# Bringing the row maxima into the queries of a cross attention by products and ACT copies, in a decoder layer on eight cores

**Profile.** How to read it: one execution, slowest core, us unless ns; L and a number is a source line. 1 busy time by engine, 2 the same in 40 slices (tenths; PEclk the granted TensorE clock), 3 DMA queues, 4 the chain that set the end, 5 groups by cost and what they waited for, 6 DMA issues and landing times.

```text
span 277.4 us, 5783 instructions; the slowest of 8 cores (274.5 to 277.4 us)
## 1 busy us (share of the span) xinstructions
PE 242.2 (87%) x2324; PEld 174.0 (63%) x2324; DVE 153.0 (55%) x359; ACT 135.3 (49%) x267; POOL 68.6 (25%) x101
## 2 busy tenths in 40 slices
PE   1699999997879858879789799998977999999995
PEld 1276665676768646534355476676645764799995
DVE  0532248526873354498768968877840004275355
ACT  3032223485972243344485477668454770475231
POOL 6000330133140210024059700000569300009300
PEclk9999999999999999999999999999997999999999
DMA  5999970000002999999354040030032500000001
GB/s 134 246 311 257 280 204 0 2 0 2 0 0 61 137 132 133 130 135 117 105 137 116 2 116 2 0 119 0 4 107 85 156 2 0 0 2 0 2 0 38
DMA packets 18792, 22.73 MB, mean 82 GB/s; under 512 B 2411, under 2 KB 15404, under 8 KB 18766
## 3 DMA queue, kind: packets, MB, share of 16 engines
q1 hardware_dynamic: 18766, 22.37, 36.7%
HBM read 16.24 MB, written 0.26 MB: 60 GB/s over the span
## 4 chain that ended last, share of the span: by engine, by line
PE 63%; DVE 19%; issue 5%; DMA 4%; POOL 4%; ACT 3%; SPq 1%; DVEq 0%; ACTq 0%
PE psum L559 13%; PE psum L754 8%; PE psum L675 7%; PE psum L564 7%; PE psum L736 7%; PE psum L718 6%; PE psum L655 5%; DVE copied L1117 4%; DVE xmax L1113 3%; PE psum L586 3%; PE psum L645 2%; DMA X<-in_x 2%; DMA QS<-mT 2%; DVE PA L1030 2%; DVE ks_wq L1075 2%
## 5 line engine op out<-in xcount | busy, mean ns | idle before, releaser
L925 ACT ACTIVATE PX<-psum 128x1024 f32<-128x1024 f32 (+1 forms) x52 | 53.3, 1025 | 28.2 <-PE psum L736 27.7
L1113 DVE TENSOR_REDUCE xmax<-psum 128x1 f32<-128x448 f32 (+1 forms) x104 | 53.2, 557 | 14.3 <-PE psum L718 13.5
L1287 POOL TENSOR_TENSOR w3p<-w,w3p 128x512 fp32r<-128x512 f32 (+1 forms) x30 | 31.7, 1088 | 29.6 <-ACT w3p L943 29.1
L754 PE MATMUL psum<-PX,Vc 128*17 128x128 f32 (+1 forms) x896 | 35.2, 279 | 1.0 <-ACT PX L925 0.5
L675 PE MATMUL psum<-ks_made 128*128 128x512 f32 (+2 forms) x56 | 26.5, 632 | 3.0 <-DMA ks_made<-in_wT_v 2.5
L754 PEld LDWEIGHTS psum<-PX,Vc 128*17 128x17 f32 (+1 forms) x896 | 20.1, 97 | 10.4 <-issue 6.4
L559 PE MATMUL psum<-XT,w3p 128*128 128x256 f32 x192 | 24.2, 283 | 0.3 <-issue 0.3
L559 PEld LDWEIGHTS psum<-XT,w3p 128*128 128x128 f32 x192 | 23.4, 191 | 0.8 <-issue 0.8
L718 PE MATMUL psum<-ks_made,QS 112*128 112x448 bf16 x64 | 18.9, 337 | 1.5 <-ACT copied L918 0.7
L718 PE MATMUL psum<-ks_wq,QS 112*128 112x448 bf16 x64 | 18.8, 338 | 1.5 <-DVE xmax L1113 1.4
L586 PE MATMUL psum<-identb 128*128 128x512 bf16 x72 | 18.8, 379 | 0.0
(11 more groups left out here) (161 smaller groups left out, 386.3 us busy)
## 6 DMA issues: line engine op xcount, KB each, us to landing
ks_made<-kp SPq DMA_DIRECT2D x14, 200.1 KB, 8.6
ks_wq<-kp SPq DMA_DIRECT2D x14, 200.1 KB, 18.1
ks_wq<-in_L_attn_Wq SPq DMA_DIRECT2D x4, 512.0 KB, 10.9
wo<-in_L_attn_Wo SPq DMA_DIRECT2D x1, 2048.0 KB, 12.0
w<-in_L_ffn_Wg SPq DMA_DIRECT2D x8, 256.0 KB, 3.0
w<-in_L_ffn_Wu SPq DMA_DIRECT2D x8, 256.0 KB, 3.6
w<-in_L_ffn_Wd SPq DMA_DIRECT2D x8, 256.0 KB, 4.6
ctxk<-in_ctx SPq DMA_DIRECT2D x1, 768.0 KB, 12.7
```

What stands on the lines that cost most here:

```text
L754: mm = pe.matmul(OBv[32 * r:32 * r + VW, v // (MIX + 1), gg * P:(gg + 1) * P], Vc[0:kn, v, HH * half + h, :], PX[0:kn, s % XP_RING, gg, r ...
L925: act.activation(PX[0:kn, s % XP_RING, :, :], psum[0:kn, b:b + 2, :], ACT.Exp, scale=float(XD) ** -0.5).then_inc(done, 1)
L1113: dve.tensor_reduce(xmax[:, ph, h, c:c + 1], src[:, 0:MAX_CHUNKS[c][1]], X_AXIS, ALU.max).then_inc(done, 1)
L1287: ins = pool.tensor_tensor(w3p[ex][:, 1, j, f, :], w3[:, ex % W_RAW, j, f, :], w3p[ex][:, 0, j, f, :].bitcast(F32), ALU.subtract)
```

**Timings so far.**

- time, median of 3 runs: 280.89 us (280.29 to 281.66)
- the profiled execution: its own time: 279.19 us
- its span, slowest core: 277.4 us (cores 274.5 to 277.4)
- TensorE busy: 242.2 us, 87%
- VectorE (DVE) busy: 153.0 us, 55%
- ScalarE (ACT) busy: 135.3 us, 49%
- GpSimd (POOL) busy: 68.6 us, 25%
- chain that ended last: PE 63%, DVE 19%, issue 5%, DMA 4%, POOL 4%, ACT 3%
- of it, DMA into QS from mT: 2%

**Task.**

```python
scale = 1.0 / sqrt(16)
q = rms_norm(linear(x, q_w, q_b), norm_q_w).reshape(B, L, 16, 16)
k = rms_norm(linear(ctx_txt, k_w, k_b), norm_k_w).reshape(B, -1, 16, 16)
k_img = rms_norm(linear(ctx_img, k_img_w, k_img_b), norm_k_img_w).reshape(B, -1, 16, 16)
def attention(q, k, v):
    scores = einsum('bqhd,bkhd->bhqk', q, k) * scale
    probs = softmax(scores, axis=-1)
    return einsum('bhqk,bkhd->bqhd', probs, v)
out = attention(q, k_img, v_img) + attention(q, k, v)
```

**Modification.** The maxima of one phase are reduced and negated by one DVE instruction straight into two new columns of `qparts`, the bf16 tile that holds the split queries with the query on the partition. `mpost` is now two steps of four products each: columns 96 to 113 of `qparts` (the last query part and the two maxima) are the stationary side, the identity the moving one, and ACT copies the 18 rows of four heads from PSUM into QS. The transpose, the DVE copy to `mT` and the DMA are gone. Of the `warm` products around the first `mpost`, 13 and 8 become 6 and 4. The rest of the diff renames views and shapes.

```diff
...
+TOPROW = XD * (NPART - 1)
...
-    ev += [("mred", 0), ("warm", 4, 13), ("mpost", 0), ("warm", 4, 8), ("qr", 1), ("wd", 0), ("wd", 1), ("wrd",), ("xb", 0), ("xb", 1)]
+    ev += [("mred", 0), ("warm", 4, 6), ("mpost", 0, 0), ("mpost", 0, 1), ("warm", 4, 4), ("qr", 1), ("wd", 0), ("wd", 1), ("wrd",), ("xb", 0), ("xb", 1)]
...
-        end[s1] += [("mpost", ph)]
+        end[s1] += [("mpost", ph, i) for i in range(2)]
...
-        qparts = sb("qparts", [P, NT, NH, NPART, XD], BF16)
+        qparts = sb("qparts", [P, NT, NH, XROWS], BF16)
+        qpart = qparts[:, :, :, 0:KROWS].rearrange("p u h (i d) -> p u h i d", d=XD)
-        xmax = sb("xmax", [P, NPH, HH, NCHK])
-        mtop = sb("mtop", [P, 2, HH])
-        mneg = sb("mneg", [P, 2 * HH])
-        mT = sb("mT", [2 * HH, P], BF16)
+        xmax = sb("xmax", [P, NPH, HH, 2, NCHK - 1])
...
-            kind = qparts[0:2, :, :, :, :].rearrange("p u h i d -> p (u h i d)")[:, 0:NKEY]
+            kind = qparts[0:2, :, :, :].rearrange("p u h n -> p (u h n)")[:, 0:NKEY]
...
-        mneg_ready, m_rows = sem("mneg_ready"), sem("m_rows")
+        mneg_ready = sem("mneg_ready")
...
-                elif kind_ == "mpost":
-                    wait_read(sp, *e)
-                    half, qt = PHASES[arg[0]]
-                    sp.dma_start(QS[KROWS:XROWS, 2 * half:2 * half + 2, :, qt * P:(qt + 1) * P].rearrange("p g h n -> p (g h) n"),
-                                 mT[:, :]).then_inc(m_rows, 16)
                 elif kind_ == "wrd":
...
-                        mm = pe.matmul(dst[0:KROWS, h * P:(h + 1) * P], qparts[:, u, 4 * g + h, :, :].rearrange("p i d -> p (i d)"),
-                                       identb[:, :], start=True, stop=True)
+                        mm = pe.matmul(dst[0:KROWS, h * P:(h + 1) * P], qparts[:, u, 4 * g + h, 0:KROWS], identb[:, :], start=True, stop=True)
                 elif kind_ == "mx":
...
                 elif kind_ == "mpost":
+                    half, qt = PHASES[arg[0]]
-                    pe.transpose(dst[0:2 * HH, 0:P], mneg[:, :], ident[:, :]).then_inc(done, 1)
+                    for h in range(4):
+                        mm = pe.matmul(dst[TOPROW:XROWS, h * P:(h + 1) * P], qparts[:, qt, HH * half + 4 * arg[1] + h, TOPROW:XROWS], identb[:, :],
+                                       start=True, stop=True, tile_position=(0, TOPROW))
+                    mm.then_inc(done, 1)
                 elif kind_ == "st":
...
-                        pe.wait_ge(m_rows, 16 * (ph + 1))
+                        wait_all_read(pe, [("mpost", ph, i) for i in range(2)])
...
-                        act.activation(qparts[:, u, :, s0 + 1:s1, :],
-                                       qparts[:, u, :, s0:s0 + 1, :].to_broadcast([P, NH, s1 - s0 - 1, XD]), ACT.Copy).then_inc(q_copied, 1)
+                        act.activation(qpart[:, u, :, s0 + 1:s1, :],
+                                       qpart[:, u, :, s0:s0 + 1, :].to_broadcast([P, NH, s1 - s0 - 1, XD]), ACT.Copy).then_inc(q_copied, 1)
                 elif kind_ == "qx":
...
+                elif kind_ == "mpost":
+                    half, qt = PHASES[arg[0]]
+                    wait_full(act, *e)
+                    act.activation(QS[TOPROW:XROWS, 2 * half + arg[1], :, qt * P:(qt + 1) * P],
+                                   src[TOPROW:XROWS, :].rearrange("p (h n) -> p h n", h=4), ACT.Copy).then_inc(done, 1)
                 elif kind_ == "st":
...
-            dve.memset(xmax[:, :, :, :], NO_SCORE).then_inc(sums_cleared, 1)
+            dve.memset(xmax[:, :, :, :, :], NO_SCORE).then_inc(sums_cleared, 1)
...
-                    part = [qparts[:, u, :, s0, :] for s0, _ in QSLOT]
+                    part = [qpart[:, u, :, s0, :] for s0, _ in QSLOT]
...
-                    dve.tensor_reduce(xmax[:, ph, h, c:c + 1], src[:, 0:MAX_CHUNKS[c][1]], X_AXIS, ALU.max).then_inc(done, 1)
+                    w, i = divmod(c, NCHK - 1)
+                    dve.tensor_reduce(xmax[:, ph, h, w, i:i + 1], src[:, 0:MAX_CHUNKS[c][1]], X_AXIS, ALU.max).then_inc(done, 1)
                 elif kind_ == "hm":
-                    dve.tensor_scalar(text, text, NO_SCORE, NO_SCORE, ALU.max, ALU.max, accum_out=xmax[:, arg[0], arg[1], 0:1]).then_inc(copied_max, 1)
+                    dve.tensor_scalar(text, text, NO_SCORE, NO_SCORE, ALU.max, ALU.max, accum_out=xmax[:, arg[0], arg[1], 0, 0:1]).then_inc(copied_max, 1)
                 elif kind_ == "mred":
-                    dve.tensor_reduce(mtop[:, 0, :], xmax[:, ph, :, 0:NCHK - 1], X_AXIS, ALU.max)
-                    link(dve.tensor_copy(mtop[:, 1, :], xmax[:, ph, :, NCHK - 1]))
-                    dve.tensor_scalar(mneg[:, :], mtop[:, :, :].rearrange("p k h -> p (k h)"), -1.0, None, ALU.mult).then_inc(mneg_ready, 1)
-                elif kind_ == "mpost":
-                    ph = arg[0]
-                    wait_full(dve, *e)
-                    if ph:
-                        dve.wait_ge(m_rows, 16 * ph)
-                    dve.tensor_copy(mT[:, :], src[0:2 * HH, 0:P]).then_inc(done, 1)
+                    half, qt = PHASES[ph]
+                    dve.tensor_reduce(qparts[:, qt, HH * half:HH * (half + 1), KROWS:XROWS], xmax[:, ph, :, :, :], X_AXIS, ALU.max,
+                                      negate=True).then_inc(mneg_ready, 1)
                 elif kind_ == "otr":
```

**Predicted.** TensorE, in order and nearly always busy elsewhere, bounds the kernel, so only phase borders can pay: -2.0 first, -1.6 last, +0.4 middle, sum -3.2 us, giving 277.6 us; range 276.2 to 279.5.

**Effect.** The kernel now needs 1.5% less time.

The kernel with the change takes 276.49 us in the median, against 280.59 us (279.88 to 281.66) for the kernel before on the same chip. The ratio is 0.9846, with a 95% interval of 0.9804 to 0.9887: 4.3 us less, between 3.2 and 5.5. A time is a median of all runs, while a ratio, and the microseconds less worked out from it, compare only runs in which no die ran at a lower clock, so that two medians can lie a little further apart or closer than the ratio says.

What follows compares the result with a forecast made beforehand.

Steps and rivals of the forecast that it cites:

- the last border: Start of the fourth phase: DMA idle 1.40 us and negation wait 0.96 both go, 2.4 together; after costs, 1.6 us less.
- the first border: Transpose to first score product, 3.74 us before: new products, copies and single reduction save 2.4 us, counted as 2.0.
- Middle borders: Second and third borders: no DMA wait; added products cost 0.4 us each, shorter DVE chain returns 0.3 once; together +0.4.
- This should arrive: Behind the last border, attention and expert products keep TensorE busy to the end, so the 3.2 us gain reaches 277.6 us.
- The strongest way to the other side: Three later borders: copies delay exponentials by 1.2 us, products add 0.45; 5.0 us paid against 3.7 won, 282.2 us; slower: 0.06.

**Why the prediction was right on the sum and wrong on the last border.**

The forecast was 277.6 us, 3.2 us less than before (280.89 less 3.2 is 277.7); measured were 276.49 us and 4.3 us less (3.2 to 5.5). The side was right. That the sum came so near was partly luck: the last border was counted 1.9 us too small, and the first border and the middle ones about 0.4 us each too favourable.

**The main cause.** Before, at the last border, the fourth phase waited for a DMA that brought the maxima in. It stood on its queue behind three expert weight loads, the first of which waited until GpSimd was done with the weights before: on core 5 the loads were issued from 204.00 us on, and the small DMA at 205.43, 0.7 us after its data were ready. TensorE idled 1.84 us for it in the mean of the cores, after 0.96 us for a stretched negation, and then on six of eight cores its granted clock fell to 1.2 GHz for a time. All of it went: from the third phase's tile 10 (the value product right behind the maxima's step) to the fourth's 19.26 us became 16.42, and the stretch ahead of it lost 0.68. With the change at this border alone the kernel took 277.11 us against 281.04, ratio 0.9876 (0.9801 to 0.9950). With nothing changed but the three loads put behind the small DMA it took 277.68 us, ratio 0.9867 (0.9795 to 0.9940).

**The step that failed** is the term for this border. It read "the DMA costs 1.40 of idle time", added 0.96 for the negation, took off 0.8 for products and copies and counted 1.6 us; measured were 3.52. Three things were missed.
- The clock: on a core whose clock held, the stretch behind the border took 16.26 us plus the DMA wait (17.66 with a wait of 1.40); the others took up to 2.4 us more, 1.2 in the mean of all eight. Six identity products in the idle time, with the DMA and the negation as they were, kept the clock at 1.00 and gave 1.7 us (ratio 0.9941, 0.9904 to 0.9978). The page before showed the dip, a 7 in the clock line at 208 to 215 us, and the prediction did not use it.
- The core: the timeline that the forecast read was of core 2, with a DMA wait of 1.40 and no fall of the clock. The others waited up to 2.41, 1.84 in the mean. Core 2 was as slow as any for another reason: it reached the first reduction at 134.66 us, where the mean was 132.95.
- The price: the waits and the clock come to 1.84 + 0.96 + 1.16 = 3.96 us, so products and copies cost about 0.4 there, not 0.8.

This case's traces agree with the Trainium skill, page "TensorE: Matmul & The Clock Gate", Part 1: a block that watches how busy the array has lately been gates the clock. Here cores 2 and 3 idled 1.40 and 1.43 us for the DMA, and only core 3 fell; what set them apart no run shows.

**First border: right on the core that was read, too large for the rest.** Forecast 2.4 us on the path and 2.0 counted; core 2 won 2.51 (4.50 to 1.99 us from reduction to first scores), the mean 1.60, as on five of the eight cores the DMA wait there had been only 0.5 to 0.7 us. With the new way at this border alone the slowest core gained nothing that can be measured (ratio 0.9992, 0.9954 to 1.0030), while the mean span of a core fell by 0.9 us: at the second border the negation then fell on GpSimd's weight work on six cores instead of one or two, and the mean wait for it was 1.58 us, against 0.84 to 1.33 in four kernels with the old first border. With the single reduction put in as well it paid (ratio 0.9917, 0.9886 to 0.9948, for the two). What the forecast left out is the clock: with 13 warm products cut to 6 TensorE idled 1.84 us here, and on two of the eight cores the clock fell behind it, for about 1.0 us each. In the three kernels with this first border it fell there on two, one and four cores of eight, with the old one on none in four kernels and on two cores in a fifth; no run changed the number of warm products alone.

**Middle borders: right in kind, too small.** Forecast +0.4 us together for the products less a shorter DVE chain; measured +0.15 and +0.57. The price was larger: at the third border, where neither kernel waits for the maxima, it was the whole 0.57 us, of which 0.20 on core 5 was TensorE's wait for a copy to free its bank. The copies did fit into ACT's idle time. The reduction was worth more too, 0.67 us at the second border instead of 0.3, since in other cores the steps it replaces were stretched: the wait fell from 0.84 us in the mean to 0.17. The two cores with the clock fall at the first border gave back 0.2 in the mean.

**"This should arrive": right.** From the fourth phase's tile 10 to the end it is 52.47 us before and 52.57 after.

**The strongest way to the other side** was that the copies delay the exponentials in full at three borders. At the last one they did delay one, and the value products behind it started 0.2 us later than before (core 5); at the second and third ACT still idled 0.42 us ahead of its next exponential. The sum of this way was off as well: it set 3.7 us won against 5.0 paid, but the same forecast had 2.0 us at the first border and 2.4 at the last before costs, 4.4 in all, and with these it comes to 281.5 us, not 282.2.

**What to carry to other kernels.**

A small transfer on a queue that also carries bulk loads waits for whatever those loads wait for: the same DMA with three weight loads put behind it instead of ahead took the kernel from 281.04 to 277.68 us (ratio 0.9867, 0.9795 to 0.9940), most of the gain of the rewrite. Price an idle gap of TensorE with what the clock does behind it, and read the gap on all cores: the slowest core's trace may be slow for another reason. When one border is made faster, look at what its later steps now fall on; here a 1.6 us gain at the first border did not reach the slowest core, in part because two DVE instructions of 0.16 and 0.17 us were stretched to 1.2 at the next.

**What the runs showed of the hardware.**

- DVE instructions on 8 or 16 elements a partition, a copy and a tensor_scalar, took 0.16 and 0.17 us alone. While GpSimd subtracted one weight tile from another, three instructions in 3.7 us, the copy took 0.16 to 1.27 us, and each of the 37 tensor_scalar that fell on it 1.13 to 1.23. The negating reduction of 48 elements took 0.20 or 0.21 us at every border of every core, in 53 cases beside that GpSimd work. The trace agrees with the Trainium skill, page "SBUF — State Buffer", section "Who interferes with whom": copy and tensor_scalar can take the port pair that DVE shares with GpSimd and then wait for a whole instruction of the other, and tensor_reduce on trn2 never does.
- At the last border the granted clock fell from 2.4 to 1.2 GHz behind idle gaps of 1.4 to 4.5 us, down to 0.50 of full in a four-us window, on some cores and not on others with gaps as long: with the new first border alone it held on a core that had waited 2.37 us and fell on one that had waited 1.56. With six products of 0.24 us each in the gap, and 0 to 1.34 us of it left, it fell on none of the eight cores.
